# Attention in an encoder layer as a pipeline three batches deep, with q formed in small groups inside it

## The chip, the cores and the metric

The kernel runs on one core of a Trainium2 chip. The metric is the device time of one execution in microseconds. Engines: PE (TensorE), DVE (VectorE), ACT (ScalarE), POOL (GpSimd), and SP, which issues most transfers. Matmuls write PSUM, eight banks of 128 partitions by 512 float32.

## The reference, cut to what matters

Only the first of three layers, a cross attention, is changed. Batch 16, 64 tokens each, model width 512, 16 heads of 32; one head of keys and values of 32 for all query heads. The context has 1601 rows.

```python
x = x + xattn(layernorm(x), ctx, ctx, w_q, w_kv, w_concat)
# in xattn (mem and kv are the same context, so each key counts twice and the softmax is that of one copy)
qh = (q @ w_q).reshape(B, L, 16, 32).transpose(0, 2, 1, 3)
k, v = split(ctx @ w_kv)
attn_prob = softmax(einsum('bhid,bjd->bhij', qh, k) / sqrt(32))
out = einsum('bhij,bjd->bhid', attn_prob, v) ; return out @ w_concat
x = x + attn(layernorm(x), ...)   # a state space layer, unchanged
x = x + ffn(layernorm(x), ...)    # a routed layer, unchanged
```

## The kernel before

Every engine has one program; they meet at semaphores only, and each runs its program in the order written. Values are split in a float16 high half and a float16 low half and multiplied as three products; keys stand in `ks` as high, low and high rows, queries in `qs` as high, high and low, so that one matmul of 96 rows has all three.

**Ahead of attention.** SP loads eight tiles of x (L320), then weight pieces of 512 KB (L324), wkv, the first context (L337), nine small tensors (L340 to L342), more pieces, and the second context once q is done (L345 to L347). POOL splits each weight piece with three operations (L422, L424, L426). Layer norm goes by four tiles: DVE takes moments (L1111, L1112) and normalises (L1129), PE transposes (L447), ACT takes the high half (L915), DVE the low half (L1146). Then q: eight groups of 12 products of 512 columns (L466) in banks 2, 3, 6, 7; ACT copies the high half in four pieces (L930), DVE makes the copy (L1169) and the low half in four pieces (L1172). DVE's memset of the scale rows is L1162.

**A batch of attention.** `batch(b)` on PE (L555) goes through KT = 13 steps of 128 keys. In a step `s2` (L535) makes scores, keys by 1024 query columns, in two banks; ACT takes the exponential of both banks at once (L949); `pv` (L550) multiplies by V and by ones into bank 4. PE runs s2 one step ahead. Around `pv` stands the preparation of the next batch, with three banks 5 to 7 in turn (`item_bank`, L472): `kv` (L483) in steps 0 and 1, copied by ACT (L940, L941), K's low half and copy by DVE (L1185, L1187); V turned by 13 transposes (L496) in step 3, copied by DVE (L1195, L1197); in steps 3 to 10 four blocks a step of scores (L507) whose maxima DVE takes one bank at a time (L1203); then all maxima together (L1205), a transpose (L513) and the shift of `qs` (L1208). The step's s2 subtracts the maximum through these shift rows. `finish` (L1214) on DVE takes a reciprocal of the sums (L1216) and the product (L1218), ACT and DVE split the result (L954, L1179). The next batch's first `pv` waits for `finish`. `ks` and `vv` have two buffers. The loop of batches 2 to 13 is a loop on the engine; the others are written out.

**Order on SP.** For each batch four weight pieces go out to memory split (L331, L332) and the next come in (L324), then the context of the batch after next, once its K and V buffer is used (L360, L361).

**Constants on DVE.** Between the preparation of batch 0 and batch 1 stands a block of constants for the later layers (L1226 to L1243), the products of `sel_a` (L1231) the longest.

## Time and profile before

| what | us |
|---|---|
| median of three runs | 1580.79 (1580.53 to 1588.64) |
| the profiled execution | 1594.4 |
| its span | 1592.7 |
| PE, DVE, ACT, POOL busy | 1352.7, 1058.1, 597.6, 226.4 |

The profile is one execution of its own, so durations below come from the 1592.7 us and not from the median. A group row gives busy us and the mean ns of one instruction; durations of matmuls overlap, so the price of a matmul in a stream is the distance between starts. "Idle before" with an arrow names what ended an engine's wait.

### The profile page before, as it was taken

The numbers are of one execution on the slowest core, as the hardware profiler recorded it, in microseconds if no ns is written. First come the engines' busy times: TensorE is split into PE (matmuls) and PEld (weight loads), VectorE is DVE, ScalarE is ACT, GpSimd is POOL, SyncE is SP. The second block draws the span as 40 slices with busy tenths as digits, with TensorE's granted clock in tenths as the row PEclk, the third lists the DMA queues.
The fourth block names the chain that finished last, engine by engine and source line by source line (L and its number), as shares of the span: only waits on it lengthen the run. The fifth ranks groups of instructions, "written<-read, shape, count | busy, mean of one in ns | idle before, by whom it ended". The sixth has DMA issues, their size and how long they took to land.

```text
span 1592.7 us, 28420 instructions
## 1 busy us (share of the span) xinstructions
PE 1352.7 (85%) x11346; PEld 611.3 (38%) x11346; DVE 1058.1 (66%) x2150; ACT 597.6 (38%) x855; POOL 226.4 (14%) x169
## 2 busy tenths in 40 slices
PE   4489999999999999955859898986788989997778
PEld 2123333333333333322324454443333544453333
DVE  5897667766666676466887787767554777553642
ACT  2524444444554444525423323331343332222320
POOL 5266445554520000000000000000000000000000
PEclk9769899999999999977989998997799998997879
DMA  6178655665552210000222232321113334332101
GB/s 223 62 277 295 236 190 208 214 214 188 188 183 101 104 48 1 1 27 1 80 86 87 87 114 87 117 89 54 53 63 103 114 94 113 113 114 60 57 33 47
DMA packets 52028, 180.09 MB, mean 113 GB/s; under 512 B 6432, under 2 KB 6816, under 8 KB 49888
## 3 DMA queue, kind: packets, MB, share of 16 engines
q1 hardware_dynamic: 51936, 178.80, 33.0%
q8 instruction: 65, 1.06, 0.3%
q14 instruction: 27, 0.22, 0.0%
HBM read 147.32 MB, written 31.46 MB: 112 GB/s over the span
## 4 chain that ended last, share of the span: by engine, by line
PE 62%; DVE 21%; ACT 7%; DMA 4%; issue 4%; SPq 1%; POOL 1%; DVEq 0%; ACTq 0%; POOLq 0%
PE ps L550 13%; PE ps L689 12%; PE ps L507 7%; PE ps L483 6%; PE ps L535 6%; DMA arena<-norm_rows 3%; PE ps L728 3%; PE ps L612 3%; PE ps L818 3%; DVE arena L1307 2%; DVE arena L1302 2%; PE ps L882 1%; PE ps L595 1%; DVE wst L1329 1%; DVE arena L1208 1%
## 5 line engine op out<-in xcount | busy, mean ns | idle before, releaser
L949 ACT ACTIVATE arena<-ps 128x1024 f32<-128x1024 f32 (+1 forms) x208 | 211.4, 1024 | 261.7 <-PE ps L535 260.9
L1203 DVE TENSOR_REDUCE arena<-ps 128x1 f32<-128x400 f32 (+1 forms) x512 | 259.4, 567 | 44.7 <-PE ps L507 44.0
L689 PE MATMUL ps<-arena,wh 128*128 128x512 f16 x1024 | 253.3, 404 | 10.5 <-ACT arena L1020 10.5
L689 PEld LDWEIGHTS ps<-arena,wh 128*128 128x128 f16 x1024 | 103.0, 103 | 159.2 <-issue 47.9
L550 PE MATMUL ps<-arena 128*32 128x256 f32 (+1 forms) x1664 | 139.0, 406 | 26.0 <-ACT arena L949 24.7
L507 PE MATMUL ps<-arena 96*128 96x400 f16 (+1 forms) x512 | 150.4, 363 | 0.2
L535 PE MATMUL ps<-arena 104*128 (+2 forms) x416 | 126.7, 393 | 8.7 <-DVE arena L1208 8.7
L550 PE MATMUL ps<-arena,ones 128*32 128x256 f32 (+1 forms) x1664 | 132.2, 389 | 0.0
L689 PE MATMUL ps<-arena,wl 128*128 128x512 f16 x512 | 121.0, 379 | 0.0
L426 POOL TENSOR_TENSOR wl<-wst,wh 128x1024 f16<-128x1024 f32 x52 | 111.6, 2146 | 4.3
L1404 DVE TENSOR_TENSOR wst<-wst,arena 128x2048 f32<-128x2048 f32 x16 | 36.7, 2292 | 112.5 <-DMA arena<-norm_rows 112.5
L483 PE MATMUL ps<-arena 128*64 128x400 f32 (+1 forms) x512 | 96.8, 522 | 13.1 <-issue 13.1
L1302 DVE TENSOR_TENSOR arena<-arena 128x128 f32<-128x128 f32 x256 | 74.7, 292 | 32.8 <-ACT arena L992 24.3
L1043 ACT ACTIVATE arena<-ps 128x512 f32<-128x512 f32 x64 | 38.3, 598 | 153.3 <-PE ps L689 106.4
L1185 DVE SCALAR_TENSOR_TENSOR arena<-ps,arena 32x401 f16<-32x401 f32 (+1 forms) x64 | 36.5, 571 | 85.0 <-ACT arena L941 84.7
L728 PE MATMUL ps<-arena 32*64 32x64 f32 x2048 | 72.6, 307 | 18.7 <-issue 17.5
L422 POOL TENSOR_SCALAR wh<-wst 128x1024 f16<-128x1024 f32 x52 | 54.7, 1053 | 228.0 <-DMA wst<-in_w 197.2
L507 PEld LDWEIGHTS ps<-arena 96*128 (+1 forms) x512 | 39.6, 99 | 113.8 <-DVE arena L1203 92.7
L1307 DVE TENSOR_TENSOR arena<-arena 128x128 f32<-128x128 f32 x256 | 74.7, 292 | 8.7
L728 PEld LDWEIGHTS ps<-arena 32*64 32x64 f32 x2048 | 66.9, 217 | 28.4 <-issue 24.3
L447 PE MATMUL ps<-ident,arena 128*128 128x128 f32 x112 | 26.0, 389 | 60.7 <-DVE arena L1129 60.6
L689 PEld LDWEIGHTS ps<-arena,wl 128*128 128x128 f16 x512 | 50.1, 98 | 60.4
(209 smaller groups left out, 1787.6 us busy)
## 6 DMA issues: line engine op xcount, KB each, us to landing
arena<-in_ctx SPq DMA_DIRECT2D x16, 3202.0 KB, 11.2
wst<-in_w SPq DMA_DIRECT2D x52, 512.0 KB, 7.0
wh<-w SPq DMA_DIRECT2D x46, 512.0 KB, 3.7
wl<-w SPq DMA_DIRECT2D x46, 512.0 KB, 4.5
arena<-norm_rows SPq DMA_DIRECT2D x64, 256.0 KB, 4.8
w<-wh SPq DMA_DIRECT2D x48, 256.0 KB, 3.6
w<-wl SPq DMA_DIRECT2D x48, 256.0 KB, 5.1
norm_rows<-arena SPq DMA_DIRECT2D x16, 256.0 KB, 2.0
```

The lines of the kernel that those rows point to most:

```text
L422: nc.gpsimd.tensor_scalar(wh[:, d, lo], st, WS, 0.0, ALU.mult, ALU.add).then_inc(s_whi, 1)
L426: nc.gpsimd.tensor_tensor(wl[:, d, lo], st, wh[:, d, lo], ALU.subtract).then_inc(s_wlo, 1)
L483: last = mm(o[64 * r:64 * r + 64, 0:n], wkv[:, c, :], ctx[u][:, c, k0:k0 + n], start=(c == 0), stop=(c == DC - 1))
L507: mm(o[:, 0:n], qs[0:96, bass.ds(b * 1024 + i * P, P)], ks[u][0:96, k0:k0 + n], start=True, stop=True).then_inc(s_item, 1)
L535: last = mm(ps[0:nk, 2 * s + q, :], ks[u][0:104, kt * P:kt * P + nk], qs[0:104, bass.ds(b * 1024 + q * 512, 512)], start=True, stop=True)
L550: last = mm(ps[32 * j:32 * j + 32, 4, 256 * k:256 * k + 256].rearrange("p (c t) -> p c t", c=DC), a, pr[s][0:nk, :].rearrange("p (c j t) - ...
L689: last = mm(bank(j), a[:, c, j % 2, :], b[:, c, :], start=(k == 0), stop=(k == 3 * VC - 1))
L728: last = mm(ps[T * e:T * e + T, 6 + h % 2, col:col + T], one_batch(bt[32 * h:32 * h + 32, j, :], 2 * bp + e), one_batch(ct[32 * h:32 * h + ...
L949: f(pr[s][0:nk, :].rearrange("p (q n) -> p q n", q=2), ps[0:nk, 2 * s:2 * s + 2, :], ACT.Exp, scale=SC).then_inc(s_exp, 1)
L1203: V.tensor_reduce(mxp[:, i, k:k + 1], ps[:, 5 + p % 3, 0:w], AX.X, ALU.max).then_inc(s_itemfree, 1)
L1302: V.tensor_tensor(rm.rearrange("p j (r s) -> p j r s", r=2), p_.unsqueeze(1).to_broadcast([P, 2, 2, NS]), coef[:, 0:2, k, :].unsqueeze(2). ...
L1307: V.tensor_tensor(w[:, :, t + 1, :], rm, sk[:, :, t, :], ALU.add).then_inc(s_rec, 1)
```

## The change

It makes the pipeline three batches deep. While batch b is in its 13 steps, the maxima of batch b + 1 are taken, K, V and, up to b = 9, one group of q of batch b + 2 are formed, and the first two units of b + 2's maxima are taken in steps 11 and 12.

- A unit is two blocks of 401 keys in two banks (4 and 5, or 6 and 7), 16 units a batch, and one maximum over both. `UNITS_AT` says how many units of b + 1 stand in each step.
- s2 uses banks 0 and 1, one half of 512 queries each, and ACT takes one exponential for each half. The first unit of a step stands between the halves.
- Bank 2 is for `pv`. Bank 3 (SIDE) is for all side work in a fixed order: K and V in steps 0 and 5, q in step 9, the turn of V in step 12; each use waits for DVE to have read the one before (`s_side`).
- `ks` and `vv` have three buffers. K's copy in `ks` is one operation of 801 columns that follows the release of the bank.
- q's weights are split by ACT and DVE; q is formed in 12 groups `QG` (first tile, tiles, first quarter of heads, quarters). x's layer norm goes tile by tile, in loads of 1, 3 and 4 tiles; ACT normalises in place of DVE.
- K and V of batch 0 are formed after four tiles of x are turned; the other four are turned between the units of batch 0. K and V of batch 1 are formed there too.
- The block of constants on DVE stands ahead of `q_lo(0)`. The small loads are issued by ACT. POOL sets the scale rows. The loops are all written out.

The core of the diff:

```diff
+UNITS = 16
+ITEMS = UNITS + 1
+EARLY = 2
+UNITS_AT = (2, 1, 1, 1, 1, 2, 2, 1, 1, 2, 0, 0, 0)
+KV_AT, Q_AT, V_AT, TURN_AT = (0, 5), 9, 12, 10
+XG = ((0, 1), (1, 4), (4, 8))
+QG = [(0, 1, 0, 4), (1, 1, 0, 4), (2, 2, 0, 2), (2, 2, 2, 2)] + [(t0, 2, m, 1) for t0 in (4, 6) for m in range(4)]
+PVB, SIDE = 2, 3
 DS, AS = 4096.0, 16.0
...
+        uses = [("q", 0), ("kv", 0, 0), ("kv", 0, 1), ("vt", 0), ("q", 1), ("kv", 1, 0), ("kv", 1, 1), ("vt", 1)]
+        for b in range(B - 2):
+            uses += [("kv", b + 2, 0), ("kv", b + 2, 1)] + [("q", b + 2)] * (b + 2 < len(QG)) + [("vt", b + 2)]
+        use_no = {use: k for k, use in enumerate(uses)}
...
+            load_x(0)
...
             sp.dma_start(wkv[:, :, :], wkv_in).then_inc(s_wkv, 16)
+            load_x(1)
+            load_x(2)
             sp.dma_start(ctx[0], ctx_in[0]).then_inc(s_ctx[0], 16)
...
+                sp.wait_ge(s_kvp, 2 * (b - 1))
...
+            def q_products(i):
+
+                t0, nt, m0, nm = QG[i]
+                wait(pe, s_side, use_no["q", i])
+                pe.wait_ge(s_xlo, t0 + nt)
+                w = nt * P
+                for m in range(nm):
+                    k = 0
+                    for a, b in ((wqh, xah), (wqh, xal), (wql, xah)):
+                        for c in range(DC):
+                            last = mm(bank(SIDE)[:, m * w:(m + 1) * w], a[:, c, (m0 + m) * P:(m0 + m + 1) * P],
+                                      b[:, c, t0 * P:t0 * P + w], start=(k == 0), stop=(k == 3 * DC - 1))
...
+            def kv(b, p):
+
                 if p == 0:
+                    pe.wait_ge(s_ctx[b % 2], 16 * (b // 2 + 1))
+                pe.wait_ge(s_side, use_no["kv", b, p])
...
             def v_turn(b):
+
+                pe.wait_ge(s_side, use_no["vt", b])
...
+            def unit_banks(b, n):
+
+                wait(pe, s_itemfree, ITEMS * b + n - 1)
+                return 4 + 2 * ((ITEMS * b + n) % 2)
+
+            def s1(b, n):
+
+                o = unit_banks(b, n)
+                i, part = divmod(n, 2)
+                if n == 0:
+                    pe.wait_ge(s_kc, 2 * (b + 1))
+                    pe.wait_ge(s_side, use_no["q", q_group(b)] + 1)
+                for e in range(2):
+                    k0 = (KB - 1) * (2 * part + e)
+                    last = mm(ps[:, o + e, 0:KB], qs[0:96, b * 1024 + i * P:b * 1024 + (i + 1) * P], ks[b % 3][0:96, k0:k0 + KB],
+                              start=True, stop=True)
                 last.then_inc(s_item, 1)
 
...
+            def s2(b, kt, q):
+
+                n = 2 * (KT * b + kt) + q
+                nk = min(P, NKEY - kt * P)
+                wait(pe, s_exp, n - 1)
+                if kt == 0 and q == 0:
+                    pe.wait_ge(s_itemfree, ITEMS * (b + 1))
+                mm(ps[0:nk, n % 2, :], ks[b % 3][0:104, kt * P:kt * P + nk],
+                   qs[0:104, b * 1024 + q * 512:b * 1024 + q * 512 + 512], start=True, stop=True).then_inc(s_s2, 1)
...
+            x_turn(0)
+            x_turn(1)
+            pe.wait_ge(s_wql, 2)
+            q_products(0)
+            x_turn(2)
+            x_turn(3)
+            pe.wait_ge(s_wkv, 16)
+            kv(0, 0)
+            kv(0, 1)
+            v_turn(0)
+            q_products(1)
+            pe.wait_ge(s_const, 7)
+            for n in range(UNITS):
+                if n in (2, 4, 6, 8):
+                    x_turn(3 + n // 2)
+                if n == 10:
+                    kv(1, 0)
+                if n == 13:
+                    kv(1, 1)
+                s1(0, n)
+            turn_max(0)
+            v_turn(1)
+            for n in range(EARLY):
+                s1(1, n)
+            for q in range(2):
+                s2(0, 0, q)
...
+                    nb, nkt = (b, kt + 1) if kt + 1 < KT else (b + 1, 0)
+                    n = units_before(kt)
+                    if nb < B:
+                        s2(nb, nkt, 0)
+                    if b + 1 < B and UNITS_AT[kt] > 0:
+                        s1(b + 1, n)
+                    if b + 2 < B and kt >= KT - EARLY:
+                        s1(b + 2, kt - (KT - EARLY))
+                    if nb < B:
+                        s2(nb, nkt, 1)
+                    if b + 2 < B:
+                        if kt in KV_AT:
+                            kv(b + 2, KV_AT.index(kt))
+                        if kt == Q_AT and b + 2 < len(QG):
+                            q_products(b + 2)
+                        if kt == V_AT:
+                            v_turn(b + 2)
+                    pv(b, kt)
+                    if b + 1 < B:
+                        if UNITS_AT[kt] > 1:
+                            s1(b + 1, n + 1)
+                        if kt == TURN_AT:
+                            turn_max(b + 1)
...
+            x_root(0)
+            x_normal(0)
+            wq_hi(0)
+            wq_hi(1)
+            x_hi(0)
+            x_root(1)
+            x_normal(1)
+            x_root(2)
...
+                for q in range(2):
+                    n = 2 * k + q
+                    act.wait_ge(s_s2, n + 1)
+                    f(pr[k % 2][0:nk, 512 * q:512 * q + 512], ps[0:nk, n % 2, :], ACT.Exp, scale=SC).then_inc(s_exp, 1)
...
+                    probs(b, kt)
+                    if b + 2 < B:
+                        for p in range(2):
+                            if kt in (KV_AT[p] + 1, KV_AT[p] + 2):
+                                kv(b + 2, p, kt - KV_AT[p] - 1)
+                        if b + 2 < len(QG) and kt == Q_AT + 1:
+                            q_hi(b + 2, 0, 4)
+                    if kt == 3 and b:
+                        attn_hi(b - 1)
+            attn_hi(B - 1)
...
+            def q_lo(i):
+
+                t0, nt, m0, nm = QG[i]
+                dve.wait_ge(s_qhi, i + 1)
+                bs = slice(2 * t0, 2 * (t0 + nt))
+                rows = [qs[32 * r:32 * r + 32, :].rearrange("p (b h t) -> p b h t", b=B, h=H)[:, bs, 4 * m0:4 * (m0 + nm), :] for r in range(2)]
+                V.tensor_copy(rows[1], rows[0])
                 for j in range(4):
+                    hi, lo = (qs[32 * r:32 * r + 32, :].rearrange("p (b m j t) -> p j m b t", b=B, m=4, j=4)[:, j, m0:m0 + nm, bs, :]
+                              for r in (0, 2))
+                    src = ps[32 * j:32 * j + 32, SIDE, 0:nm * nt * P].rearrange("p (m b t) -> p m b t", m=nm, b=2 * nt)
+                    for one in {1: [(slice(None), 0)], 2: [(slice(None), 0), (slice(None), 1)],
+                                4: [(slice(None), slice(None), 0), (slice(None), slice(None), 1)]}[nm]:
+                        last = V.scalar_tensor_tensor(lo[one], src[one], 1.0 / WS, hi[one], ALU.mult, ALU.subtract)
+                last.then_inc(s_side, 1)
...
+            def k_lo(b, p):
+                for r in range(2):
+                    k0, w = BLK[2 * p + r]
+                    dve.wait_ge(s_khi, 4 * b + 2 * p + r + 1)
+                    last = V.scalar_tensor_tensor(ks[b % 3][32:64, k0:k0 + w], ps[64 * r:64 * r + 32, SIDE, 0:w], XS,
+                                                  ks[b % 3][0:32, k0:k0 + w], ALU.mult, ALU.subtract)
+                last.then_inc(s_side, 1)
+                cols = slice(BLK[2 * p][0], k0 + w)
+                V.tensor_copy(ks[b % 3][64:96, cols], ks[b % 3][0:32, cols]).then_inc(s_kc, 1)
...
+            x_moments(0)
+            x_scales(0)
+            wq_lo(0)
+            wq_lo(1)
+            x_lo(0)
+            x_moments(1)
+            x_scales(1)
+            x_moments(2)
+            x_scales(2)
+            x_lo(1)
...
+            q_lo(0)
+            x_lo(2)
+            x_lo(3)
+            for p in range(2):
+                k_lo(0, p)
+            v_copy(0)
+            for i in range(UNITS):
+                if i == 2:
+                    q_lo(1)
+                unit_max(0, i)
+                if i in (3, 5, 7, 9):
+                    x_lo(i // 2 + 3)
+                if i == 11:
+                    k_lo(1, 0)
+            k_lo(1, 1)
+            row_max(0)
+            shift(0)
+            v_copy(1)
+            for i in range(EARLY):
+                unit_max(1, i)
+            for b in range(B):
+                if b:
+                    finish(b - 1)
+                for kt in range(KT):
+                    if b + 1 < B:
+                        for i in range(units_before(kt), units_before(kt + 1)):
+                            unit_max(b + 1, i)
+                        if kt == TURN_AT - 1:
+                            row_max(b + 1)
+                            shift(b + 1)
+                    if b + 2 < B:
+                        for p in range(2):
+                            if kt == KV_AT[p] + 3:
+                                k_lo(b + 2, p)
+                        if kt == Q_AT + 2 and b + 2 < len(QG):
+                            q_lo(b + 2)
+                        if kt == V_AT:
+                            v_copy(b + 2)
+                        if kt >= KT - EARLY:
+                            unit_max(b + 2, kt - (KT - EARLY))
+                    if b and kt == 4:
+                        attn_lo(b - 1)
+            finish(B - 1)
+            attn_lo(B - 1)
```

## Rows read from the trace of the kernel before

**Rows 1.** The page: busy us and share of the span of each engine.

```profile
PE 1352.7 (85%) x11346; PEld 611.3 (38%) x11346; DVE 1058.1 (66%) x2150; ACT 597.6 (38%) x855; POOL 226.4 (14%) x169
```

**Rows 2.** Windows: us, busy us (and count) of each engine, granted clock, DMA share, GB/s.

```profile
0.00:101.20 101.20, 55.92 (x206) 21.90 (x207) 76.03 (x132) 31.08 (x55) 42.73 (x40) 0.79 0.48 170
...
178.50:218.15 39.65, 37.50 (x315) 14.49 (x314) 24.67 (x48) 17.58 (x23) 21.63 (x16) 0.87 0.54 191
218.15:253.25 35.10, 32.93 (x313) 13.07 (x313) 24.14 (x48) 17.56 (x23) 12.65 (x9) 1.00 0.61 215
...
505.15:543.30 38.15, 35.98 (x315) 14.15 (x316) 24.30 (x48) 17.63 (x23) 0.00 (x0) 0.91 0.22 86
```

**Rows 3.** Timeline of PE in batch 3: start, us, what [idle before].

```profile
218.11 2.91 PE L483 MATMUL ps<-arena 128*64 128x401 f32 x16
220.94 0.64 PE L550 MATMUL ps<-arena 128*32 128x256 f32 x8
...
228.58 0.64 PE L550 MATMUL ps<-arena 128*32 128x256 f32 x8 [1.64 <-ACT arena L949]
...
230.13 0.99 PE L496 MATMUL ps<-ident,arena 32*128 32x32 f32 x13
231.05 0.52 PE L507 MATMUL ps<-arena 96*128 96x401 f16 x2
...
234.81 0.52 PE L507 MATMUL ps<-arena 96*128 96x400 f16 x2
235.16 0.59 PE L535 MATMUL ps<-arena 104*128 x2
```

**Rows 4.** Timeline of PE at the transposes of V in a slow batch.

```profile
335.53 1.43 PE L496 MATMUL ps<-ident,arena 32*128 32x32 f32 x13
```

**Rows 5.** Chain of waits in the last batch, which has no scores for maxima.

```profile
660.59 1.01 PE ps L550 x16
661.60 0.54 PE ps L535 x2
```

**Rows 6.** Groups of the whole span: ACT at 1024 and at 512 columns.

```profile
L949 ACT ACTIVATE arena<-ps 128x1024 f32<-128x1024 f32 x192 | 195.1, 1024 | 242.1 <-PE ps L535 241.3
...
L1043 ACT ACTIVATE arena<-ps 128x512 f32<-128x512 f32 x64 | 38.3, 598 | 153.3 <-PE ps L689 106.4 <-DVE wst L1404 46.9
```

**Rows 7.** Timeline of DVE in batch 3.

```profile
222.11 0.57 DVE L1185 SCALAR_TENSOR_TENSOR arena<-ps,arena 32x401 f16<-32x401 f32 x1 [2.84 <-ACT arena L941]
...
250.91 1.22 DVE L1208 TENSOR_TENSOR arena<-ps,arena 8x1024 f32 x1 [0.67 <-PE ps L513]
252.16 1.76 DVE L1216 RECIPROCAL arena<-ps 128x256 f32<-128x256 f32 x1
```

**Rows 8.** Groups of instructions up to 674 us.

```profile
L1172 DVE SCALAR_TENSOR_TENSOR arena<-ps,arena 32x512 f16<-32x512 f32 x32 | 22.0, 688 | 0.4
...
L1111 DVE BATCH_NORM_STATS2 stats<-x 128x6 f32<-128x512 f32 x8 | 5.5, 692 | 4.1 <-DMA x<-in_x 3.9
```

**Rows 9.** Timeline of PE before the first batch.

```profile
25.34 1.89 PE L466 MATMUL ps<-arena,wh 128*128 128x512 f16 x8
...
27.93 1.89 PE L466 MATMUL ps<-arena,wh 128*128 128x512 f16 x8
...
72.40 7.55 PE L483 MATMUL ps<-arena 128*64 128x401 f32 x32 [13.11 <-issue]
```

**Rows 10.** The chain of waits near the end: 96 products of 32 columns.

```profile
1524.35 2.69 PE ps L836 x96
```

**Rows 11.** Timeline of DVE before the first batch.

```profile
101.18 0.63 DVE L1228 TENSOR_SCALAR ah<-amat 32x32 f16<-32x32 f32 x1
...
102.05 5.01 DVE L1231 TENSOR_TENSOR sel_a<-ah,ident 32x1024 f16<-32x1024 f16 x2
107.08 1.22 DVE L1231 TENSOR_TENSOR sel_a<-al,ident 32x1024 f16<-32x1024 f16 x1
...
111.23 0.57 DVE L1185 SCALAR_TENSOR_TENSOR arena<-ps,arena 32x401 f16<-32x401 f32 x1
```

409 lines of the change are left out of this document (169 added, 240 removed).

## The prediction

> **What bounds the kernel now.** I read the page first: PE is busy 85% of the span, DVE 66%, ACT 38% [rows 1]. The windows by stage then cut the span at the first product of K and V of each batch [rows 2]: 101.2 us before the first batch's exponentials, then sixteen batches up to 673.6, then 919.1 that the change leaves alone. A quiet batch takes 35.10, with PE busy 32.93, DVE 24.14 and ACT 17.56: PE bounds it and idles 2.2. Of that, 1.64 is one wait, of the second step for the probabilities while PE stands ready to turn V [rows 3]. Six of the fifteen batches that turn V take 37 to 42 (0, 2, 6, 10, 11 and 14; two of them stand in the rows, at a granted clock of 0.87 and 0.91) [rows 2]; in each the clock falls from 2.4 to 1.2 GHz about at the transposes of V, which take 1.43 there instead of 0.99 [rows 3, 4]. So a slow stretch costs 3.0 (38.15 against 35.10), once 4.5. Before the first batch DVE is busy 76 of 101 and the clock is 0.79: that stretch is a relay between engines, not a bound of one.
>
> **The cost of a batch after.** PE's products, from starts: one step of scores and probabilities 1.54 with its changes between the two kinds of matmul [rows 5], times 13 = 20.0. A pair of 400-column products for the maxima 0.35 (234.81 to 235.16), times 16 = 5.6. K and V 2.83 (218.11 to 220.94), twice = 5.7. Turning V 0.92 (230.13 to 231.05) [rows 3]. The turn of the maxima about 0.2. Sum 32.4; before, the same sum plus 2.2 of idle time and about 0.5 of waits for a bank makes the 35.1. This sum is a batch in which PE never waits. The split exponentials: ACT takes 1.02 for 1024 columns now and will take two of 0.60 [rows 6]; ACT's batch becomes some 20 of 32, and with two halves in flight PE finds each half ready. I cost it at nothing; the cover is the 1.0 of probabilities behind it. If it fails, each step pays up to 0.2. The unit of two banks is 802 elements: with 0.57 at 401 and 0.69 at 512 [rows 7, 8] one maximum is 1.0, about 0.93 from start to start; 16 make 15, some 1 less than 32 separate ones. DVE stays at 25 of 35. Nothing gained, no cover lost.
>
> **Queries as side work.** 512-column products come 0.216 apart (25.34 to 27.93 for twelve) [rows 9], so 256 columns cost 0.108 at least; 32-column ones with full weights come 0.028 apart [rows 10], so 0.136 at most. Twelve make 1.3 to 1.6; I take 1.5, nearer the top, as weights are short of cover. Batches 2 to 9 carry one such group, batches 0 and 1 two (3.0). The groups also bring waits through the one side bank. (A batch has steps 0 to 12.) Step 9's product waits until DVE has finished K's low half of step 8: 0.3. Step 10 turns the maxima: the last unit comes late in step 9, its maximum ends 1.15 into step 10, the turn follows at 1.6, the shift (1.22 [rows 7]) starts at 2.1 and ends 1.6 into step 11. Only then does DVE take q's low half: a copy of about 0.4 and four pieces of 256 at 0.42 (down the line from 0.69 at 512 [rows 8]), 2.1 in all, to 3.7. PE reaches V's turn 2.7 after the start of step 11 and waits 1.1; behind it stand the turn, the last probabilities of the batch, and through them DVE's reciprocal. In batches 0 and 1 q's low half is a larger copy and eight pieces, 4.0: the wait is 3.0. So a batch with one group is 32.4 + 1.5 + 0.3 + 1.1 = 35.3, one of the first two 38.7.
> The Trainium skill (TensorE: Matmul & The Clock Gate, Back-to-back issue gap) puts streams of 128-column products with their weight loads at 81 ns each. By it the first two groups, 48 of these each, would cost 3.9 and not the 3.4 that I take; no row here has that size.
>
> **The sum of the batches.** Two of 38.7 = 77.4; eight of 35.3 = 282.4; four without queries (10 to 13) 32.4 each = 129.6. Batch 14 has 14 units and no K and V: 20.0 + 4.9 + 0.2, and here nothing covers the reciprocal (1.76 [rows 7]) and product ahead of the next probabilities: 1.8. So 26.9. The last: 20.0 + 2.1 = 22.1. Sum 538.4. To that 3.0 for a first batch that begins at the low clock, as now, and 6.0 for two slow stretches behind the waits of 3 of batches 0 and 1: 547.4, against 673.6 - 101.2 = 572.4.
>
> **Ahead of the first batch.** The first x tile and the query weights lead the queue of SP, ACT and DVE split the weights in place of POOL. Nine small loads move to ACT's queue, some 4.5 of its time, covered by the first tile's way. On DVE: moments of a tile 0.9 (0.69 [rows 8] and small work after it), weights' low halves 1.2 each (the 0.69 at 512 taken to 1024), low half of a tile 0.69, moments of three tiles 2.8. With ACT's parts between, PE starts the first group at 17.6, an estimate; its 48 products of 128 columns lie between 0.054 and 0.082 by the same two rows, I take 0.07, and it ends at 21. Then DVE has four more moments and the block of constants that stood at 101.18 to 111.23, 10.0 long [rows 11]: it now stands ahead of q_lo(0), from 23.9 to 33.9. q's low half of eight pieces 4.1: 38. The first product of K and V at the low clock 4.7 (7.55 for the two, one fast [rows 9]), ACT 2.0 (four copies of 400 columns, below the 0.60 of 512 [rows 6]), DVE 0.6, the second 4.7, 2.7 more, V's turn and copy 2.2, the second q group 5.2 cold: 60.7. Maxima start at 61.5; q_hi 2.4 and q_lo 4.1 hold DVE to 67.5. Fourteen units 13.0, four low halves of x tiles 2.8, K's low halves 3.4, idle DVE behind K and V of batch 1 (2.3 and 3.5), and maximum, turn and shift 2.1: 94.6. I take 95, against 101.2. It has all of batch 0's maxima and K, V and two units of batch 1 in it.
> The block's price has two ends: 7.5 if every sel_a product takes 1.22 (10.0 less 5.01 plus 2.44), 10.0 as it was, when the first two took 5.01 beside POOL [rows 11]. I take 10.0, since POOL splits pieces then too.
> The Trainium skill (SBUF — State Buffer, Who interferes with whom) says a DVE instruction with two SBUF inputs is shut out by a POOL instruction that reads SBUF. The 5.01 for two agrees. By the rule the block costs 7.5 in any gap of POOL's and the sum falls by 2.5.
> The context of batch 0 is issued no later than now and of batch 1 some 65 us earlier: hidden. POOL's memsets of the scale rows (before, DVE's) are done long before the maxima. SP's later pieces and contexts wait for K and V of two batches back, and lead by more than a batch.
>
> **Forecast.** End of attention 95 + 547.4 = 642.4 against 673.6: 31.2 gained. The profiled execution took 1594.4, its span 1592.7; the median of the runs is 1580.8, 13.6 lower. I take the same difference off the median: 1549.6, say **1550**; 1535 to 1568 by the bounds above.
>
> **Rivals.** *Waits vanish.* DVE reaches q_lo in time and the side bank never holds PE: 8 x 1.4 and 2 x 3.3 fewer, 17.8; no slow stretches, 9; products before the first batch at the full clock, 9. Then 1550 - 36 = **1514**. For it: DVE has 10 us of slack a batch. Against: the chain of steps 9 to 12 is one of order, not of load. *The gain is eaten by bursts.* Units need two free bank pairs; four of them fall in steps 5 and 6, next to K's low halves and the reciprocal. At 2.0 a batch for 13 batches: **1576**, within 0.5%. *Slower: the clock falls at V's turn in every batch.* Now it falls in six of fifteen; V's turn then stood behind a wait of 1.64, and will stand behind one of 1.1 to 3.0, with K and V of the next batch right after it, 2.8 long and twice that at the low level. Twelve more stretches at 3.0 to 4.5, the dearest row taken: 1550 + 54 = **1604**. It decides from seven or eight stretches on. Against: nine of fifteen waits did not bring it. *That the change does not do as it says*: PE runs its queue in order, so a third buffer helps only if its order leaves DVE time; this is the second rival.
>
> **Numbers.** Forecast 0.52, waits vanish 0.25, eaten 0.13, slower 0.10. Faster by over 0.5% (8 us, about what a measurement can tell) 0.77, within 0.13, slower 0.10. The range 1514 to 1590 holds the forecast, half of the first rival, the second, and the cheap end of the third.
>
> **What would show it.** Right: batches 10 to 13 near 32.4, batches 2 to 9 near 35.3 with a wait of 1.1 at V's turn, the first exponentials near 95, constants of 10 us on DVE ahead of q's first low half. Wrong: a batch of 2 to 9 at 34 or less (the wait is not there), slow stretches in most batches, or a first batch before 88 or after 102.

## The result, and the profile after

The changed kernel takes 1574.26 us, the median of seven executions (1568.35 to 1576.41); beside it the kernel before took 1582.24 (seven, 1580.53 to 1588.78). The ratio is 0.9934, 95% interval 0.9909 to 0.9958: 0.7% faster, where the prediction had 2.0% (31.2 of 1580.8). 1574.3 lies in the range of 1514 to 1590, but outside the 1535 to 1568 of the prediction's own bounds, and the gain of 8 us is a quarter of the 31.2 forecast.

The profiled execution took 1575.9, its span 1573.1. The page's engines, beside [rows 1]:

```profile
PE 1343.3 (85%) x11490; PEld 626.9 (40%) x11490; DVE 1037.6 (66%) x1895; ACT 623.7 (40%) x1090; POOL 225.4 (14%) x166
```

The windows of the kernel after, cut where each batch's first product of K and V starts, answer to [rows 2] (us; busy time and count of PE, PEld, DVE, ACT, POOL; granted clock; DMA share; GB/s):

```profile
0.00:103.34 103.34, 51.45 (x263) 27.84 (x265) 67.42 (x113) 30.30 (x53) 62.22 (x51) 0.74 0.72 266
103.34:144.62 41.28, 38.28 (x339) 16.57 (x340) 26.20 (x36) 20.69 (x38) 27.01 (x20) 0.91 0.71 260
...
223.42:258.24 34.82, 33.82 (x327) 14.24 (x328) 26.33 (x35) 20.05 (x40) 17.06 (x13) 1.00 0.59 216
258.24:294.75 36.51, 35.51 (x326) 14.73 (x328) 25.90 (x35) 20.03 (x40) 17.23 (x13) 0.95 0.56 206
...
537.46:569.71 32.25, 32.25 (x314) 13.14 (x316) 22.76 (x30) 18.54 (x36) 0.00 (x0) 1.00 0.01 2
...
654.03:1573.00 918.97, 760.03 (x6227) 379.70 (x6226) 602.22 (x1300) 289.90 (x457) 1.81 (x1) 0.88 0.25 78
```

A batch without q (the fifth row) takes 32.25 and PE is busy all of it: that is the sum of products that the prediction made (32.4). A quiet batch with a group of q takes 34.8 (forecast 35.3); the one after it 36.5, at a granted clock of 0.95. Attention ends at 654.0 (before 673.6, forecast 642.4), and the rest takes 919.0, as before (919.1). All that PE waits for from 103 us to the end of attention, from the view of waits (total us, times, longest; L1275 and the like are lines of the kernel after):

```profile
PE ps L516 <- DVE arena L1275: 13.3, 10, 3.0
PE ps L563 <- DVE arena L1323: 3.9, 2, 2.0
PE ps L494 <- DVE arena L1287: 1.7, 10, 0.2
```

L516 turns V, L1275 makes q's low half: the wait at V's turn was forecast (14.8 in ten). It is 2.83 and 3.01 in batches 0 and 1, 1.62 in batch 7, and 0.83 in the seven others. L563 behind L1323 is the probabilities' product of batches 14 and 15 behind the finish of the sums, 3.9 in two, as forecast. PE's timeline shows what came with these waits (start, us, what):

```profile
254.15 0.38 PE L550 MATMUL ps<-arena 104*128 104x512 f16 x1
255.36 0.99 PE L516 MATMUL ps<-ident,arena 32*128 32x32 f32 x13 [0.83 <-DVE arena L1275]
...
258.17 4.60 PE L507 MATMUL ps<-arena 128*64 128x401 f32 x16
```

Three us after a wait of 0.83 the sixteen products of K and V (L507) take 4.60 and not 2.91: the clock is at its lower level, 1.2 GHz. PE's windows of 1 us show it (busy time and count of PE, granted clock, DMA share, GB/s):

```profile
255.00:256.00 1.00, 0.64 (x10) 1.00 0.03 12
...
258.00:259.00 1.00, 1.00 (x6) 0.71 0.15 57
259.00:260.00 1.00, 1.00 (x4) 0.50 1.05 385
```

Read over such windows, the clock is low for 44.4 us in eight stretches between 96 us and the end of attention. PE does half the work in them, so each costs about half its length, 22 us in all (an estimate). The first, 98.0 to 104.8, follows a wait of 3.15 for batch 0's maxima and lies across the start of batch 0 at 100.3; the others follow V's turns (five: both long waits, the one of 1.62, two of the seven of 0.83) and the waits of batches 14 and 15.

Ahead of attention, the constants on DVE (beside [rows 11]) and what stood behind them:

```profile
23.51 0.66 DVE L1342 TENSOR_SCALAR ah<-amat 32x32 f16<-32x32 f32 x1
...
24.42 5.00 DVE L1345 TENSOR_TENSOR sel_a<-ah,ident 32x1024 f16<-32x1024 f16 x2
29.44 1.96 DVE L1345 TENSOR_TENSOR sel_a<-al,ident 32x1024 f16<-32x1024 f16 x1
31.43 1.42 DVE L1348 CAST sel<-ident 32x1024 f16<-32x1024 f32 x1
32.86 2.51 DVE L1349 CAST sel<-ident 32x1024 f16<-32x1024 f32 x1
...
37.68 1.98 DVE L1354 TENSOR_TENSOR nit<-nit 128x1 f32<-128x1 f32 x1
...
40.27 1.05 DVE L1268 COPY arena<-arena 32x2048 f16<-32x2048 f16 x1
```

```profile
44.55 5.60 PE L507 MATMUL ps<-arena 128*64 128x401 f32 x16 [19.56 <-DVE arena L1275]
```

The block lasts from 23.51 to 40.27, 16.8 us where 10.0 were costed, and PE stands 19.56 us until K and V of batch 0.

### The profile page after: what moved, and what is told of

It is laid out like the page before. It is cut to its first block, busy times and chain, and to the rows that moved or that the text cites. A ratio compares the mean times of both kernels' runs of the same rounds, so it can differ in the third digit from the quotient of the medians.

```text
span 1573.1 us, 27393 instructions
## 1 busy us (share of the span) xinstructions
PE 1343.3 (85%) x11490; PEld 626.9 (40%) x11490; DVE 1037.6 (66%) x1895; ACT 623.7 (40%) x1090; POOL 225.4 (14%) x166
## 4 chain that ended last, share of the span: by engine, by line
PE 61%; DVE 26%; ACT 5%; DMA 4%; issue 3%; SPq 1%; ACTq 0%; DVEq 0%
PE ps L563 12%; PE ps L724 11%; PE ps L507 7%; PE ps L550 6%; PE ps L534 5%; DVE arena L1451 3%; DVE arena L1446 3%; DMA arena<-norm_rows 3%; PE ps L763 3%; PE ps L647 3%; PE ps L853 3%; DVE arena L1448 2%; PE ps L494 1%; DVE arena L1275 1%; PE ps L917 1%
## 5 line engine op out<-in xcount | busy, mean ns | idle before, releaser
L1304 DVE TENSOR_REDUCE arena<-ps 128x1 f32<-128x802 f32 x256 | 248.7, 989 | 154.1 <-PE ps L534 152.5
L1026 ACT ACTIVATE arena<-ps 128x512 f32<-128x512 f32 (+1 forms) x416 | 228.4, 596 | 164.8 <-PE ps L550 162.9
L724 PE MATMUL ps<-arena,wh 128*128 128x512 f16 x1024 | 252.0, 403 | 10.6 <-ACT arena L1099 10.6
L550 PE MATMUL ps<-arena 104*128 104x512 f16 (+1 forms) x416 | 157.1, 390 | 0.3 <-ACT arena L1026 0.3
L563 PE MATMUL ps<-arena 128*32 128x256 f32 (+1 forms) x1664 | 135.1, 397 | 3.9 <-DVE arena L1323 3.9
L534 PE MATMUL ps<-arena 96*128 96x401 f16 x512 | 134.6, 347 | 2.0 <-DVE arena L1304 2.0
L563 PE MATMUL ps<-arena,ones 128*32 128x256 f32 (+1 forms) x1664 | 130.6, 386 | 0.0
L507 PE MATMUL ps<-arena 128*64 128x400 f32 (+1 forms) x512 | 108.5, 573 | 23.9 <-DVE arena L1275 19.6
L451 POOL TENSOR_TENSOR wl<-wst,wh 128x1024 f16<-128x1024 f32 x50 | 108.9, 2177 | 4.2
L1016 ACT ACTIVATE arena<-ps 32x401 f16<-32x401 f32 (+1 forms) x64 | 31.9, 498 | 112.1 <-PE ps L507 111.3
L647 PE MATMUL ps<-arena,wh 128*128 128x512 f16 x256 | 69.0, 418 | 5.0 <-ACT arena L1063 2.7
L507 PEld LDWEIGHTS ps<-arena 128*64 128x64 f32 x512 | 38.0, 154 | 85.4 <-issue 79.4
```

Source lines behind the costliest of these rows:

```text
L451: nc.gpsimd.tensor_tensor(wl[:, d, lo], st, wh[:, d, lo], ALU.subtract).then_inc(s_wlo, 1)
L507: last = mm(ps[64 * r:64 * r + 64, SIDE, 0:n], wkv[:, c, :], ctx[b % 2][:, c, k0:k0 + n], start=(c == 0), stop=(c == DC - 1))
L534: last = mm(ps[:, o + e, 0:KB], qs[0:96, b * 1024 + i * P:b * 1024 + (i + 1) * P], ks[b % 3][0:96, k0:k0 + KB], start=True, stop=True)
L550: mm(ps[0:nk, n % 2, :], ks[b % 3][0:104, kt * P:kt * P + nk], qs[0:104, b * 1024 + q * 512:b * 1024 + q * 512 + 512], start=True, stop=Tr ...
L563: last = mm(ps[32 * j:32 * j + 32, PVB, 256 * h:256 * h + 256].rearrange("p (c t) -> p c t", c=DC), a, pr[k % 2][0:nk, :].rearrange("p (c ...
L647: last = mm(dst, a[:, c, cols], b[:, c, :], start=(k == 0), stop=(k == 3 * DC - 1))
```

## The experiments

Three things were open: what the block costs and why, what the waits at V's turn cost with the low clock behind them, and why the profiles differ by more than the medians. The numbers of all twelve runs come first. Medians of different rows come from different rounds, the changed kernel's being 1574.3 in one and 1572.2 in another; differences of 2 us between rows mean nothing. "First side product" is K and V of batch 2, which marks the start of batch 0; "low clock" is counted from 96 us to the end of attention.

| kernel | median us | ratio to before, 95% | first side product | end of attention | low clock us |
|---|---|---|---|---|---|
| the change | 1574.26 | 0.9934 (0.9909 to 0.9958) | 103.3 | 654.0 | 44.4 |
| again_after | 1572.21 | 0.9923 (0.9897 to 0.9948) | 101.5 | 651.7 | 44.0 |
| again_before | 1583.75 | 1.0001 (0.9970 to 1.0031) | - | 666.5 | 44.3 |
| pool_late | 1563.18 | 0.9863 (0.9815 to 0.9911) | 94.1 | 643.5 | 35.8 |
| const_late | 1558.94 | 0.9845 (0.9809 to 0.9881) | 87.5 | 636.8 | 34.0 |
| turn_after | 1556.34 | 0.9824 (0.9788 to 0.9861) | 101.8 | 635.7 | 30.7 |
| pe_only | 1559.94 | 0.9856 (0.9818 to 0.9894) | 101.3 | 638.6 | 30.3 |
| both | 1545.66 | 0.9774 (0.9735 to 0.9813) | 91.9 | 626.7 | 17.1 |
| two_banks | 1540.00 | 0.9734 (0.9694 to 0.9775) | 90.9 | 622.6 | 17.1 |
| early_none | 1583.43 | 1.0010 (0.9983 to 1.0036) | 100.6 | 662.5 | 51.1 |
| x_first | 1580.64 | 0.9985 (0.9960 to 1.0009) | 108.2 | 662.8 | 51.2 |
| filled | 1570.94 | 0.9921 (0.9894 to 0.9948) | 100.6 | 647.0 | 8.5 |
| best | 1535.24 | 0.9704 (0.9671 to 0.9737) | 84.9 | 612.8 | 10.3 |

### Do executions of one kernel differ in their slow stretches?

**again_before** is the kernel before with no edit.

> The kernel before, once more and unchanged. In the first profile of it eight stretches at the low clock lay between 96 and 676 us, 58 us in all, and the execution took 1594.4, 12 above the median of 1582.2. Theory 'runs differ': the stretches fall differently in each execution, and the first profile was one with many; another profile shows fewer or shorter ones in the batches and takes 1580 to 1589. Rival 'the profile costs': an execution that is profiled in full is always some 12 us longer; the profile again takes about 1594 and shows the same six slow batches.

**again_after** is the changed kernel with no edit.

> The changed kernel unchanged. Its time, 1568 to 1576 us in seven executions. The profiled one ran at low clock for 44.4 us of the first 676; if executions of one program differ in these stretches, this one comes to another number, with the waits and the batches' quiet time (34.80 and 32.3 us) the same.

This execution of before ends attention at 666.5 where the profiled one did at 673.6: 7.1 us apart, with 44.3 us at low clock against 58.7, and half of 14.4 is 7.2. Its span is 11.3 shorter (1581.4 against 1592.7), so another 4.2 lie behind attention. The second execution of the changed kernel has nearly the same waits (12.5 at V's turn, 13.3 in the first) and 44.0 us at low clock against 44.4. So the profile of before on which the prediction rests had more slow stretches than the second one; the changed kernel's two agree. By the second pair attention ends 14.9 earlier (666.5 to 651.7), by the first 19.6.

### What the constants cost, and who makes them dear

**pool_late** lets POOL begin its pieces of weights only when the block is done:

```diff
             for q in range(2, PIECES):
...
                 pool.wait_ge(s_wld[r], 16 * (c + 1))
+                pool.wait_ge(s_cdve, 3)
```

> POOL waits with its first weight piece until DVE's block of constants is done. Theory 'POOL holds DVE': without it beside them the block takes 7.5 to 8.5 instead of 16.8, and the first product of K and V starts 8 to 9 earlier, at about 36; the weight pieces come some 15 us later and nothing waits for them. The time falls by 6 to 9. Rival 'the block is slow of itself': it stays above 14, and the time does not fall.

**const_late** takes the block out of the start and does it in eight parts on DVE in batches 11 and 12, where DVE has 9.5 us to spare in each:

```diff
-            link(V.tensor_scalar(ah[:, :], amat[:, :], AS, None, ALU.mult))
...
-            link(V.tensor_scalar(nit[:, 3:4], nit[:, 2:3], -1.0, None, ALU.mult))
+            later = [halves_of_a, lambda: selector(0, ah), lambda: selector(32, ah), lambda: selector(64, al),
+                     lambda: ones_selector(0), lambda: ones_selector(32), small_weights, temperature]
+            slots = {(b, kt): later[4 * (b - 11) + i] for b in (11, 12) for i, kt in enumerate((2, 4, 7, 9))}
...
+                    if (b, kt) in slots:
+                        slots[b, kt]()
```

> The block of constants on DVE is taken away from ahead of q's first low half and spread over steps 2, 4, 7 and 9 of batches 11 and 12. In the changed kernel it stood at 23.51 to 40.27, 16.8 us. Theory 'it is the relay': PE waits 19.6 for q's low half and all of the block comes off, so the first product of K and V moves from 44.6 to about 28 to 31, and the first exponentials from 100 to 84 to 87; the time falls by 13 to 17 to about 1559, ratio to before 0.985. Rival 'something else stands behind it': context 0 or ACT's halves hold the first K and V, and only 3 to 8 come off. Batches 11 and 12 stay at 32.3, as DVE has 9.5 us to spare there.

DVE's timeline in pool_late, the same instructions as above:

```profile
23.17 2.44 DVE L1346 TENSOR_TENSOR sel_a<-ah,ident 32x1024 f16<-32x1024 f16 x2
25.63 1.22 DVE L1346 TENSOR_TENSOR sel_a<-al,ident 32x1024 f16<-32x1024 f16 x1
26.88 0.68 DVE L1349 CAST sel<-ident 32x1024 f16<-32x1024 f32 x1
27.57 0.68 DVE L1350 CAST sel<-ident 32x1024 f16<-32x1024 f32 x1
...
30.53 1.05 DVE L1269 COPY arena<-arena 32x2048 f16<-32x2048 f16 x1
```

With POOL at rest until 28.88 the block takes 7.7 us (22.77 to 30.5), and K and V of batch 0 begin at 34.82 in place of 44.55. So 9 of the 16.8 us are the meeting with POOL, shown by taking POOL away. The median falls by 9 to 11, where 6 to 9 was expected. In the changed kernel POOL's pieces run from 23.10 on, and they pay too (L451, 2.97 and 2.43 against 2.12 later). The Trainium skill (SBUF — State Buffer, Who interferes with whom) says that not only instructions with two SBUF inputs but also copies, casts and `tensor_scalar` in their fast modes contend with GpSimd. The trace agrees: the casts go from 0.68 to 1.42 and 2.51. The prediction had used the first half of that rule alone.

The kernel before shows the same thing in its own trace, and there it could have been read. These are POOL's and DVE's timelines beside [rows 11]:

```profile
103.01 2.97 POOL L426 TENSOR_TENSOR wl<-wst,wh 128x1024 f16<-128x1024 f32 x1
112.30 1.05 POOL L422 TENSOR_SCALAR wh<-wst 128x1024 f16<-128x1024 f32 x1 [6.31 <-DMA wst<-in_w]
...
110.46 0.16 DVE L1240 TENSOR_TENSOR nit<-nit 128x1 f32<-128x1 f32 x1
```

POOL stood idle from 105.98 to 112.30, waiting for a weight piece, while the second half of the block ran. The tiny product `nit` took 0.16 there, 1.98 in the changed kernel, and 0.92 in pool_late, where POOL had begun again.

In const_late, PE's timeline at the start:

```profile
17.27 3.92 PE L494 MATMUL ps<-arena 128*128 128x128 f16 x48
...
30.31 4.30 PE L507 MATMUL ps<-arena 128*64 128x401 f32 x16 [6.11 <-DVE arena L1275]
```

and the windows of batches 11 and 12, which now hold the block:

```profile
487.21:520.12 32.91, 32.31 (x315) 13.16 (x316) 26.52 (x35) 18.54 (x36) 0.00 (x0) 1.00 0.34 133
520.12:552.38 32.26, 32.26 (x315) 13.15 (x316) 25.45 (x39) 18.55 (x36) 0.00 (x0) 1.00 0.01 2
```

The first side product comes 15.8 us earlier (103.3 to 87.5; 14.0 against again_after), the two batches pay 0.7 between them, and the kernel is 13.3 to 15.3 us faster than the changed one, as expected. The place of the block alone cost more than the whole change gained (8.0 and 11.7 us in the two rounds).

The 48 products of q's first group take 3.92 here and 5.16 in the changed kernel, 0.082 and 0.107 each. The first number is a mean of two rates: 20 products in the 2.1 us up to 19.4, 0.106 each, as at the low clock (the changed kernel's second group, 5.14 at a granted clock of 0.50), then 16 in 0.9 us, 0.056 each. The view has no record of the clock before 19.5, so that this is the clock's rise is inferred from the rates. The Trainium skill (TensorE: Matmul & The Clock Gate, Back-to-back issue gap) has 81 ns for such products. No stretch here runs at that; the mean of 0.082 meets it by chance. The prediction's 0.07 lies between the two rates, and what it had wrong was the clock: by its rate the changed kernel's first group ran at the low one.

### What the wait at V's turn costs

**turn_after**, in step 12 of PE, issues V's transposes behind the last product of probabilities of the batch, and on DVE puts V's copy and the finish of the sums ahead of the last early maximum:

```diff
-                        if kt == V_AT:
-                            v_turn(b + 2)
                     pv(b, kt)
+                    if b + 2 < B and kt == V_AT:
+                        v_turn(b + 2)
...
-                if b:
-                    finish(b - 1)
...
                             v_copy(b + 2)
+                            finish(b)
```

> The turn of V is put behind the last probabilities of its batch instead of ahead of them, and DVE's reciprocal and product right behind the copy of V. In the changed kernel PE waits 13.3 us in ten batches ahead of the turn (0.93 in eight, about 2.9 in two). Theory 'the side bank's order costs it': the last probabilities cover 1.0 of each wait; 0.2 a batch is left and 1.8 in batches 0 and 1, batches 2 to 9 fall from 34.8 to about 34.0 and about 8 us come off the sum of waits, 8 to 12 off the time with fewer slow stretches. Rival 'the wait moves': the first probabilities of the next batch then wait for the reciprocal, and a batch stays at 34.8.

**pe_only** has the first of these two hunks alone.

> Half of turn_after: the V transposes are issued behind the probabilities' product of step 12, but the vector engine's order stays as in the changed kernel (V's copy, last early maximum, then the finish of the sums). The wait of 0.9 us at V's turn goes, but V's copy and the finish now start about 2.4 us later, and the finish stands behind the maximum of 1.0 us, so the first product of the next batch, with 1.6 us of other work ahead of it, waits for the finish. If the wait only changes its place, the quiet batch stays at 34.8 us and the time at 1571 to 1577; if the finish is covered, it is turn_after's 33.9 and 1556. Theory: the wait at the finish, 0.5 to 1.5 us in each batch from 0 to 13 (and there now in batches 10 to 13 too, which wait for nothing in the changed kernel), with slow stretches behind some: 1570 to 1580 us. Rival: it is covered, 1555 to 1560.

The waits of turn_after in the attention, and the window of a batch 2 to 9 in it:

```profile
PE ps L563 <- DVE arena L1323: 4.0, 2, 2.1
PE ps L516 <- DVE arena L1275: 3.8, 2, 2.0
```

```profile
285.23:319.16 33.93, 33.76 (x326) 1.00 0.60 221
```

The wait is gone in batches 2 to 9 and shorter in 0 and 1, 13.3 to 3.8. The batches take 33.93, and there is no low clock from batch 3 to batch 13. The start is 1.5 earlier, the end of attention 18.3: of the 16.8 between, 9.5 are the waits themselves, and 6.9 is half of the 13.7 us fewer at low clock. The median falls by 15.9 to 17.9, more than the 8 to 12 expected, which had too little for the low clock. In pe_only the theory that the wait moves to the next batch's first product behind the finish fell: such a wait appears only in batches 14 and 15, where the changed kernel has it too (2.97 for 1.98 in batch 14), and two waits of 0.66 and 0.32 stay at V's turn. Most of the gain comes from the order on PE alone: attention ends at 638.6, with 635.7 in turn_after and 651.7 in again_after, 13.1 of 16.0 us.

### Is the low clock caused by PE's idle time?

**filled** is meant to keep every wait's end where it is, and lets PE make products that nothing reads in place of standing idle:

```diff
             def s2(b, kt, q):
...
+                late = 7 * (kt == 0 and 3 <= b < 11) + 23 * (kt == 0 and 1 <= b < 3) + 15 * (kt == 1 and b >= B - 2)
+                for _ in range(late if q else 0):
+                    mm(ps[:, n % 2, 0:P], ident[:, :], ident[:, :], start=True, stop=True)
```

> The changed kernel with idle time filled: in front of the last product of scores ahead of V's turn (step 12 of batches 0 to 9) and ahead of the first sums of batches 14 and 15 the tensor engine does 7, 23 and 15 products of 128 float32 columns that nothing reads, about as long as the wait that follows (0.93 or 0.83, 2.8 to 3.0 and 1.9 us). No work starts earlier for it, so all that can be gained is the low clock behind the waits. If the idle time of the tensor engine there brings the slow stretches, they go: none in batches 2 to 15, 10 us or more less at low clock after 150 us, and the time is 5 to 9 us less, 1564 to 1569. If it is the chip's own affair when the clock falls, the stretches stay, 24 to 30 us of them between 150 and 660, and the time is 1571 to 1577, or more by what the filling overshoots (each product 0.11 to 0.13 us).

Windows of filled, and below of again_after, over the same stretches:

```profile
104.00:300.00 196.00, 195.04 (x1864) 91.99 (x1860) 136.24 (x182) 107.63 (x205) 98.08 (x70) 1.00 0.56 204
300.00:660.00 360.00, 359.14 (x3460) 157.95 (x3457) 242.58 (x317) 198.09 (x377) 62.05 (x44) 1.00 0.30 112
```

```profile
104.00:300.00 196.00, 187.53 (x1712) 78.26 (x1708) 133.49 (x180) 105.85 (x202) 96.99 (x69) 0.95 0.57 206
300.00:660.00 360.00, 350.40 (x3332) 143.48 (x3325) 240.19 (x313) 199.16 (x380) 65.19 (x46) 0.98 0.30 112
```

Not one slow stretch is left between 104.5 us and the end of attention, where again_after has seven; the 8.5 us of the table end there, before the first filled wait. The forecast of the time was missed, and by the filling's size: a product took 0.22 and not 0.11 to 0.13. Seven take 1.56 where the wait was 0.83 (once 1.6), 23 take 5.1 for 2.9, 15 take 3.35 for 1.9, which overshoots by about 12.5 in all; half of the 35.5 us fewer at low clock is 17.8; attention ends 4.6 earlier than again_after's, about the difference, though 0.9 of it is there at the first side product already. The median, 1570.9, can't be told from the changed kernel's 1572.2 to 1574.3: what is shown is the clock and not a gain in time. So the idle time of PE brings the low clock; that part is shown. It isn't luck of one execution either: the mean granted clock over the whole span is 0.910 to 0.917 in all ten executions of filled, and 0.901 to 0.908 in fourteen of the changed kernel.

The other traces agree. Each of the 64 slow stretches that begin between the first side product and the end of attention in the profiles of the changed kernel and its variants begins from 2.0 us before to 3.1 us after the end of a wait of PE, and the longer the wait, the more often one follows:

| wait of PE, us | waits | with a slow stretch |
|---|---|---|
| 0.32 to 0.71 | 13 | 4 |
| 0.83 | 35 | 14 |
| 1.25 to 1.73 | 17 | 12 |
| 1.76 to 3.6 | 36 | 34 |

### Two parts of the change undone

**early_none** has no early maxima:

```diff
-EARLY = 2
-UNITS_AT = (2, 1, 1, 1, 1, 2, 2, 1, 1, 2, 0, 0, 0)
+EARLY = 0
+UNITS_AT = (2, 2, 2, 1, 1, 2, 2, 1, 1, 2, 0, 0, 0)
```

> The changed kernel with no early maxima: all 16 units of a batch are taken during the batch before, two in each of the first three steps instead of two, one, one, and none in the last two steps. The work of each engine is the same. Theory: the early maxima only level the vector engine's load. Without them steps 1 and 2 hold one unit more, and the vector engine has at the start of a batch the finish of the sums (about 1.9 us), six maxima (6.0) and the k_lo of the side product in steps 0 to 3, 3 us per step for a tensor engine that needs 2.7: the wait comes at a unit bank or at the side bank there, 0.5 to 1 us in 12 batches, and V's turn, with no maximum ahead of the copy, waits no less (0.9): 1580 to 1586 us. Rival: the early maxima delay the finish of the sums and so cause the wait of 0.9 us at V's turn; without them it goes, with its slow stretches, and the kernel is faster, 1560 to 1570 us. Third: no difference, 1571 to 1577 us.

It is 9 to 11 us slower, so the two early maxima are worth about as much as the whole net gain of the change. The time falls in the theory's span but by another way than its own: nothing is waited for at the unit banks in any batch, and V's turn waits longer, 19.8 in all, with 51.1 us at low clock for 44:

```profile
294.66 0.99 PE L516 MATMUL ps<-ident,arena 32*128 32x32 f32 x13 [1.50 <-DVE arena L1275]
```

1.50 in place of 0.83. Two pairs of products for maxima are 0.7 of PE's work ahead of V's turn in steps 11 and 12; without them PE is there 0.7 sooner and waits for the same q_lo.

**x_first** turns all eight tiles of x ahead of K and V of batch 0, as before:

```diff
             q_products(0)
-            x_turn(2)
-            x_turn(3)
+            for i in range(2, 8):
+                x_turn(i)
             pe.wait_ge(s_wkv, 16)
             kv(0, 0)
```

with the same order on ACT and DVE.

> The changed kernel with this one part of the change undone: all transposes of x (and their halves on the scalar and vector engines) again ahead of K and V of batch 0. Four turns of x now run before kv(0,0), each at least 0.68 us of the vector engine's and a transpose and two activations in a chain over two banks, 1.3 to 2 us each: kv(0,0) begins 5 to 8 us later, near 51. Batch 0's units then lose four vector instructions of 0.68 us, 2.7 us in all, where the vector engine sets the pace. Theory: the part is worth the difference, 3 to 5 us, time 1577 to 1580. Rival: it is worth the whole chain, since batch 0's units wait for weights or for the tensor engine at low clock and not for the vector engine: 1580 to 1583. Third: it is worth nothing, 1572 to 1576, for the constants block is what kv(0,0) waits behind.

K and V of batch 0 begin at 53.5, 9 to 10 later than in the two profiles of the changed kernel, and the first side product at 108.2, 4.9 to 6.7 later. The time is 6 to 8 us longer, more than the theory's 3 to 5 and within the rival's span: the low clock has 51.2 us against 44, another 3.5.

### Versions that beat both

**both** is const_late and turn_after in one.

> The late constants block and the v_turn moved behind pv, in one kernel. Separate causes, each on its own path (the start; the end of each batch): the two gains add. By const_late's profile the first side product comes 15.8 us earlier, by turn_after's the batches from 2 on are 16.7 us shorter up to the end of attention: the first s2 near 85, the start of the product after attention near 620 (654.0 in the changed kernel), the time near 1574.3 - 15.3 - 18.0 = 1541 us, between 1536 and 1546. Rival: the constants work in the vector engine's steps of batches 11 and 12, which were free only because the tensor engine set the pace there, and the shorter start, bring back waits elsewhere; then under two thirds of the sum is left, 1552 us or more.

**two_banks** adds to both a second bank for the sums of batch 14:

```diff
+def sums_bank(b):
+    return SIDE if b == B - 2 else PVB
...
-                    wait(pe, s_pvfree, b)
+                    wait(pe, s_pvfree, b if b < B - 2 else b - 1)
```

> On top of both: the sums of batch 14 go to the side bank, free from the last side product on, so that neither the first pv of batch 14 nor that of batch 15 waits for the reading of the sums before it (1.98 and 1.90 us in the changed kernel). If the slow clock behind these waits is caused by them, the stretch of 3 to 7 us at low clock in these batches goes too: batch 14 falls from 29.05 to about 26.5 and batch 15 from 23.0 to about 21.5, in all 4 to 6 us less than both. If the clock falls there for a reason of its own, only the 3.9 us of the two waits go, and a slow stretch stays in one of them. If the exponentials set the pace of these two batches, nearly nothing goes, under 2 us.

**best** adds to two_banks 14 products that nothing reads ahead of the turn of the first maxima, and 5 and 8 ahead of the last scores before V's turn in batches 0 and 1.

> two_banks with the tensor engine's remaining waits around batches 0 and 1 filled with products that nothing reads (0.22 us each, by filled's trace): 14 ahead of the transpose of the first maxima, where it waits 3.8 us, and 5 and 8 ahead of V's turn in batches 0 and 1, where it waits 1.2 and 1.8. In two_banks the clock is low for 10.3 us after the second and third of these waits and for about 10 us from 84 to 95. Filled, these stretches go, each worth half its length: about 10 us less, 1530 us, between 1527 and 1534. If the low clock there has another cause than the idle time (the vector engine at the shared port, the DMA traffic), nothing changes, 1538 to 1542.

both gains 28.6 of the 33.2 that the two parts gain alone; the first side product comes at 91.9 and not at const_late's 87.5. Of these 4.4, K and V of batch 1 are 1.5 (4.40 against 2.91 for the same sixteen products): the granted clock from 50 to 75 us was 0.70 there and 0.79 in const_late. Up to batch 0 the two kernels have the same instructions; they ran on different chips, and which of chip and execution makes the difference wasn't tried. two_banks gains 5.7 more, as expected, but of its two waits one only changed its place: in batch 14 the second unit of the last batch now waits 1.89 for its maximum, behind the finish. best ends attention 9.8 earlier than two_banks, the size expected, but only in part by the filled waits:

```profile
77.57 3.29 PE L549 MATMUL ps<-ident 128*128 128x128 f32 x28
80.89 0.27 PE L545 MATMUL ps<-ident,arena 128*8 128x128 f32 x1
...
84.78 2.91 PE L511 MATMUL ps<-arena 128*64 128x401 f32 x16
```

K and V of batch 2 now take 2.91, at the full clock, and 4.75 in two_banks. But the turn of the first maxima stands at 80.89 here and at 84.77 in two_banks, where PE waits for the same maxima. The filling can't make DVE's maxima come earlier, so these 3.9 us are a difference between two executions, on two chips (the granted clock from 50 to 75 us is 0.78 here and 0.70 in two_banks); 5.9 are left for the filled waits. Three slow stretches are left, 10.3 us, each behind a wait: two of 0.55 and 0.57 at V's turn, one of 1.88 in batch 14. The median is only 4.8 better (six executions, 1530.5 to 1541.4, against 1537.9 to 1542.1), outside the 1527 to 1534 expected and not clear of noise. In the profiled one 3.2 of the 9.8 are given back behind attention, where the clock is low for 220.9 us and for 210.8 in two_banks, in stages that the edit leaves alone. At 1535.2 it is 3.0% below the kernel before.

## Why the prediction was wrong, step by step

- **Batch without waits, 32.4:** right, 32.25 and PE busy throughout. The split exponentials and the double maxima cost nothing, as put.
- **Queries as side work, 35.3:** right within 0.5. The twelve products took 1.41 (forecast 1.5), K's low half held them 0.17 (0.3), V's turn waited 0.83 in seven and 1.62 in one (1.1), 2.8 and 3.0 in the first two (3.0). The reasoning from the order on DVE in steps 9 to 12 held, and pe_only shows that the order on PE is its cause.
- **The first step that failed: "I cost it at 10.0", the constants block.** 16.8. The block of before had met POOL in its first instructions only, and POOL then stood idle; ahead of q_lo it stands beside POOL's pieces for its whole length. That POOL splits pieces there was in the prediction; that this would make the rest of the block dearer too was not. The block began 0.4 early and ended 6.4 late (40.27 against 33.9), and batch 0 started 5.3 late (100.3 against 95), as the relay between the two took 60.0 and not 61.1. (In that relay the terms written down add up to 60.1 at the end of the second q group, where the prediction has 60.7.) pool_late shows the cause, const_late what the place costs.
- **The second: "6.0 for two slow stretches".** With the cold start 9.0 was costed. From the start of batch 0 on the clock was low for 42.1 us, which cost about 21.1. The other terms of the batches came out 5.8 lower than put (mostly 35.3 to 34.8 in seven batches, and 2.1 in batches 14 and 15 without their stretches). Net 6.3: 553.7 for 547.4. Here the rival "slower: the clock falls at V's turn in every batch" had the mechanism: it fell behind five of ten turns, and behind both waits of batches 14 and 15. Its condition "in every batch" was too strong and its price of 3.0 to 4.5 a stretch too high (1.7 to 5.1 here, mostly 1.7 or 3.4); the cost belonged in the forecast as a part of the waits' price.
- **The third: "I take the same difference off the median".** 13.6 was taken off, against three executions; seven make it 12.2 for before and 1.6 for the change. The profile of before held 14 us more at low clock in attention than another execution of it, 7.1 us of time, and 4.2 us more behind attention. That is a property of that execution, and a forecast made as an absolute end of attention (642.4) has no right to it.
- **The sum of the miss.** 1574.3 is 24.7 above 1549.6: 11.6 for the end of attention (5.3 and 6.3), 12.0 for the difference to the median (13.6 less 1.6), 1.1 for what lies around the span (2.8 against 1.7).
- **The other rivals.** "Waits vanish" did not happen in the change; in both, two_banks and best most of them are gone, at 1546 to 1535, and that took edits which the rival did not have. "The gain is eaten by bursts" gave the right time (1576) by the wrong way: no unit bank was waited for in any batch.
- What the sum left unseen in its own size: the change gains 14.9 us of attention time by the second pair of profiles, and 13 to 15 more stood one moved block away, 12 to 14 one moved call.

What stays open: why the clock falls behind some waits of 0.83 us and not behind others of the same length (14 of 35), and why stages that no edit touches run at low clock for more time in one execution than in another.

## What to carry to other kernels

A wait on the engine that bounds the kernel costs more than its length when the clock falls behind it: here 9.5 us of waits taken away brought 16.8. Put the engine's own ready work ahead of the waiting instruction, and if there is none, fill the wait with products that nothing reads, no longer than the wait; here that took the low clock away, while its gain in the median was within the noise. Before a block is moved to a new place, look at what the neighbour on its port does there, not where it stood. And profile the kernel before twice before a difference between profile and median is carried over.

## What the runs showed of the hardware

- Of twelve waits of 0.83 to 3.0 us in a PE that is otherwise busy (537.4 of the 558 us from 96 us to the end of attention), seven were followed by low clock in the changed kernel; filled with products, none. Over the profiles of the kernel and its variants it was 14 of 35 at 0.83 us and 34 of 36 from 1.76 us on.
- The Trainium skill (TensorE: Matmul & The Clock Gate, A second HAM failure mode: psum-queue depth-cycling) tells of a kernel whose clock goes to and fro from short idle times between groups of matmuls. The runs agree: 44 us at low clock with the waits, 8.5 with them filled.
- A `TENSOR_TENSOR` of 128 by 1 float32 with two SBUF inputs on DVE took 0.16 with POOL idle (before) and 0.92 and 1.98 beside POOL's operations of 1.0 to 2.4 us (pool_late, the changed kernel): a tiny instruction can pay most of POOL's long one.
- A product of 128 float32 columns with 128 by 128 weights of the same type repeats each 0.22 us at the full clock (14 records, seven products, in 1.56), four times a quarter of the 0.216 at which products of 512 float16 columns follow each other [rows 9].
- Products of 128 float16 columns with 128 by 128 weights come 0.107 apart at the low clock and 0.056 apart in the fastest stretch of const_late.
